# A second Strassen product for the sums of squares, with the order of the first three partial products changed

## The chip, the cores and the metric

The kernel runs on one core of a Trainium2 chip. The metric is the device time of one execution in microseconds. Three runs of the kernel before gave 296.48, 296.61 and 296.74, median 296.61. TensorE multiplies 128x128 stationary tiles with moving tiles of up to 512 columns and writes to the eight banks of PSUM; VectorE and ScalarE work element by element; SyncE (SP) starts the transfers (DMA).

## The reference

All arrays are float32. B = 1024, N = 2048, D = O = 512.

```
sum_emb     = x @ emb                      # x: 1024 x 2048, emb: 2048 x 512
sum_sq      = (x * x) @ (emb * emb)
interaction = 0.5 * (sum_emb * sum_emb - sum_sq)
h           = relu(interaction @ mlp1_w.T + mlp1_b)      # 512 x 512
out         = (x @ linear_w.T + linear_b) + (h @ mlp2_w.T + mlp2_b)
```

So there are two large products over the 2048 features: x with emb and linear_w side by side (1024 columns of results), and the squares of x with the squares of emb (512 columns of results). Two small layers follow.

## The kernel before

Everything is held transposed: the 128 partitions are features (or results), x is the moving operand with 512 samples a tile, the weights are the stationary operand in tiles of 128 columns. float32 is computed in three passes: each operand is split into hi (a rounded copy in the format fp32r, made mostly by ScalarE) and lo (the operand minus hi, made by VectorE), and each product tile is three matmuls, hi hi, hi lo and lo hi. The hi and lo parts of the current step lie in rings of three slots (RING), `mov_hi`, `mov_lo` for x and `sta_hi`, `sta_lo` for weights.

**First stage, 28 steps.** x with emb and linear_w is done by Strassen's scheme in the form of Winograd: x is cut into four quarters A11, A12, A21, A22 (half of the features by half of the samples), the weights into four blocks, and seven products PA, PB, PC, PE_, PD, PF, PG are made of quarters or sums of quarters, 4 steps each; a step is 256 features, four stationary tiles of 128 columns, and so 24 matmuls. Each product accumulates in a set of four banks (`BANK_SET`: 0 is banks 0 to 3, 1 is banks 4 to 7). The order is that of the numbers given in line 18: PA (set 0), PB (set 1), PC (set 1), PE_ (0), PD (1), PF (0), PG (0). Where a product ends, ScalarE or VectorE evicts its banks, VectorE after PB, PD and PF (`evict`, L535), ScalarE after the others (L405). VectorE also makes the sums of quarters (`combine_x`, L484) and of weight blocks (`combine_w`, L505), and the lo parts (`rest_w` L520, `rest_x` L526); ScalarE makes the hi parts (`leading`, L387). Each engine runs its queue strictly in the order written. ScalarE's hi parts of step n wait until TensorE has done step n - 3 (`step_done`).

**Second stage, 16 steps.** The squares are multiplied plainly, 128 features a step, all eight banks at once, 24 matmuls a step, 384 in all. ScalarE squares each x tile and each emb tile twice, once to a float32 tile and once straight to the hi part (`squares`, L428); VectorE subtracts (L589, L532). SP loads each x tile and emb tile again, four steps ahead (`load_q`, L233).

**Tail.** VectorE subtracts the banks from the squares of the sums (L607), ScalarE and VectorE split the result (u_hi L473, u_lo L612), and TensorE runs the two layers (L359, `mlp_bank`), 96 and 108 matmuls, with ScalarE's relu (L477, L479) and VectorE's last sum (L624) between and behind.

SP's queue (L195 to L255) is also strictly in order; before the weights of step n it waits until the lo parts of step n - 3 are made (L204).

Of the kernel before, what the change touches and what calls it, by code (L numbers as in the profile page):

```python
# [10 lines left out]
P = 128  # L11
# [6 lines left out]
PA, PB, PC, PE_, PD, PF, PG = range(7)  # L18
# [12 lines left out]
RING = 3  # L31


def build(nc, xT, emb, linT, w1T, w2T, bias, outT):
# [12 lines left out]
    with ExitStack() as ctx:  # L47
# [4 lines left out]
        RING_AT, X_AT, SIG_AT, WRAW_AT, TAU_AT, S_AT, LIN_AT = 0, 48, 112, 128, 152, 168, 184  # L52
        base = (nc.sbuf_base + 31) // 32 * 32
# [6 lines left out]

        mov_hi = at("mov_hi", [P, RING * 2, NB], RING_AT, F32R)
        mov_lo = at("mov_lo", [P, RING * 2, NB], RING_AT + 12, F32R)
        sta_hi = at("sta_hi", [P, RING * 2, NB], RING_AT + 24, F32R)
        sta_lo = at("sta_lo", [P, RING * 2, NB], RING_AT + 36, F32R)
        x = at("x", [P, 32, NB], X_AT)
        sig = at("sig", [P, 8, NB], SIG_AT)
        w_raw = at("w_raw", [P, RING * 4, NB], WRAW_AT)
# [28 lines left out]
        xq_loaded = [sem(f"xq_loaded{i}") for i in range(4)]  # L96
        eq_loaded = [sem(f"eq_loaded{i}") for i in range(4)]
# [14 lines left out]
        x_sq_ready = sem("x_sq_ready")  # L112
        e_sq_ready = sem("e_sq_ready")

# [4 lines left out]
        q_summed = sem("q_summed")  # L119
# [15 lines left out]
        def slot(n):  # L135
            return n % RING * 2

# [13 lines left out]
        def w_part(n, op):  # L151
            at_ = n % RING * 4 + op * 2
            return w_raw[:, at_:at_ + 2, :]
# [19 lines left out]
        def xq_raw(k):  # L173
            return x[:, k % 4 * 2:k % 4 * 2 + 2, :]

        def xq_sq(k):
            return x[:, 8 + k % 4 * 2:8 + k % 4 * 2 + 2, :]

        def eq_raw(k):
            return sig[:, k % 4, :]  # L180

        def eq_sq(k):
            return sig[:, 4 + k % 4, :]

        def acts(i):

            return sum(4 for p in (PA, PC, PE_, PG) if p <= i)

        def dves(i):
            return sum(4 for p in (PB, PD, PF) if p <= i)  # L190
# [4 lines left out]
        def _(sp):  # L195
# [18 lines left out]


            sp.dma_start(x[:, A11 * 8, :], xT[0, :, 0:NB]).then_inc(x0_loaded[0], 16)
            sp.dma_start(w_raw[:, 0, NH:], linT[0, :, 0:NH]).then_inc(l0_loaded, 16)
            sp.dma_start(w_raw[:, 1, 0:NH], emb[1, :, 0:NH]).then_inc(w0_loaded, 16)  # L218
            for n in range(1, SL_STEPS):
                i, j = divmod(n, STEPS)  # L220
                if i == PA:
                    load_x(A11, j)
                if i == PB:
                    load_x(A12, j)
# [8 lines left out]
            def load_q(k):  # L233
                if k == 0:
                    sp.wait_ge(x_lo_ready, PD * STEPS + STEPS - 1)
                if k >= 4:
                    sp.wait_ge(x_hi_ready, SL_STEPS + k - 4)
                sp.dma_start(xq_raw(k), xT[k, :, :].rearrange("p (a n) -> p a n", a=2)).then_inc(xq_loaded[k % 4], 16)
                if k >= 4:
                    sp.wait_ge(w_hi_ready, SL_STEPS + k - 4)  # L240
                sp.dma_start(eq_raw(k), emb[k, :, :]).then_inc(eq_loaded[k % 4], 16)

            for k in range(4):
                load_q(k)
            sp.wait_ge(w_lo_ready, SL_STEPS - 1)
            sp.dma_start(w_raw[:, 0:DT, :], w1T.rearrange("t p n -> p t n")).then_inc(w1_loaded, 16)
            sp.dma_start(w_raw[:, DT:2 * DT, :], w2T.rearrange("t p n -> p t n")).then_inc(w2_loaded, 16)
            for k in range(4, KT):
                load_q(k)
# [8 lines left out]
        def _(pe):  # L258
# [4 lines left out]
            def three(bank, st, d, mt, start=False, stop=False, skip=False):  # L263
                product(bank, sta_hi, st, d, mov_hi, mt, start, skip=skip)
                product(bank, sta_hi, st, d, mov_lo, mt, skip=skip)
                return product(bank, sta_lo, st, d, mov_hi, mt, False, stop, skip=skip)
# [5 lines left out]

            for t in range(2):
                pe.wait_ge(x0_hi_ready, t + 1)
                for d in range(DT):
                    pe.wait_ge(w0_hi_ready, 3 if t else 1 + d // 2)
                    product(d, sta_hi, t, d, mov_hi, t, start=t == 0)
                pe.wait_ge(w0_lo_ready, t + 1)
                for d in range(DT):
                    product(d, sta_lo, t, d, mov_hi, t)  # L280
                pe.wait_ge(x0_lo_ready, t + 1)
                for d in range(DT):
                    mm = product(d, sta_hi, t, d, mov_lo, t)
# [5 lines left out]
            for d in range(DT):  # L289
                for t in range(2):  # L290
                    product(d, sta_hi, slot(1) + t, d, mov_hi, slot(1) + t)
            pe.wait_ge(w_lo_ready, 1)
            for d in range(DT):
                for t in range(2):
                    product(d, sta_lo, slot(1) + t, d, mov_hi, slot(1) + t)
            pe.wait_ge(x_lo_ready, 1)
            for d in range(DT):
                for t in range(2):
                    mm = product(d, sta_hi, slot(1) + t, d, mov_lo, slot(1) + t)
            mm.then_inc(step_done, 1)  # L300

            for n in range(2, SL_STEPS):
# [5 lines left out]
                for d in range(DT):  # L308

                    if j == 0 and i in (PE_, PD, PF):  # L310
                        pe.wait_ge(act_evicted, acts({PE_: PA, PD: PC, PF: PE_}[i]) - DT + d + 1)
                    if j == 0 and i in (PC, PG):
                        pe.wait_ge(dve_evicted, dves(PB if i == PC else PF) - DT + d + 1)
                    for t in range(2):
                        mm = three(BANK_SET[i] * DT + d, slot(n) + t, d, slot(n) + t,
# [9 lines left out]
            def use_for_bank(h, d, k):  # L325
                n = SL_STEPS + k
                return three(h * DT + d, slot(n), d, slot(n) + h, start=k == 0, stop=k == KT - 1)

            def wait_q(k):
                pe.wait_ge(w_hi_ready, SL_STEPS + k)  # L330
                pe.wait_ge(x_hi_ready, SL_STEPS + k)
                pe.wait_ge(x_lo_ready, SL_STEPS + k)
                pe.wait_ge(w_lo_ready, SL_STEPS + k)

            for k in range(KT - 2):
                wait_q(k)
# [321 lines left out]
```

## Time and profile before

| | us |
|---|---|
| median of three runs | 296.61 |
| the profiled execution | 296.16 |
| its span | 294.4 |
| TensorE busy | 289.0 |
| VectorE busy | 166.3 |
| ScalarE busy | 135.7 |

The span goes from the first to the last instruction of the profiled execution; its own time is 1.8 us longer for what lies around it. Busy times are shares of the span in which an engine executes. Since matmuls overlap, the busy time of TensorE does not give its pace; the distance between the starts of two matmuls does. All moments below are counted from the start of the span.

### The profile page before, as it was taken

The numbers are of one execution on the slowest core, as the hardware profiler recorded it, in microseconds if no ns is written. First come the engines' busy times: TensorE is split into PE (matmuls) and PEld (weight loads), VectorE is DVE, ScalarE is ACT, GpSimd is POOL, SyncE is SP. The second block draws the span as 40 slices with busy tenths as digits, with TensorE's granted clock in tenths as the row PEclk, the third lists the DMA queues.
The fourth block names the chain that finished last, engine by engine and source line by source line (L and its number), as shares of the span: only waits on it lengthen the run. The fifth ranks groups of instructions, "written<-read, shape, count | busy, mean of one in ns | idle before, by whom it ended". The sixth has DMA issues, their size and how long they took to land.

```text
span 294.4 us, 3222 instructions
## 1 busy us (share of the span) xinstructions
PE 289.0 (98%) x1267; PEld 235.3 (80%) x1267; DVE 166.3 (56%) x173; ACT 135.7 (46%) x166; POOL 0.2 (0%) x4
## 2 busy tenths in 40 slices
PE   7999999999999999999999999999999999999996
PEld 3788877688888888888888888888888888888885
DVE  3656369999876787986732332635432439322332
ACT  3337534435535623623646846848546424544000
POOL 0000000000000000000000000000000000000000
PEclk9999999999999999999999999999999999999999
DMA  6999998242424654439385452543510000000222
GB/s 204 375 372 372 366 308 261 100 135 79 145 77 142 192 175 131 133 109 340 133 311 188 144 179 107 156 167 107 178 38 1 0 1 2 0 0 0 86 94 107
DMA packets 31103, 44.26 MB, mean 150 GB/s; under 512 B 2288, under 2 KB 20976, under 8 KB 31088
## 3 DMA queue, kind: packets, MB, share of 16 engines
q1 hardware_dynamic: 30656, 43.53, 44.0%
q10 hardware_dynamic: 432, 0.52, 0.6%
q8 instruction: 10, 0.16, 0.2%
q14 instruction: 5, 0.04, 0.0%
HBM read 41.95 MB, written 2.10 MB: 150 GB/s over the span
## 4 chain that ended last, share of the span: by engine, by line
PE 80%; DMA 9%; DVE 6%; SPq 3%; issue 1%; ACT 1%; DVEq 0%; ACTq 0%
PE psum L260 65%; PE psum L359 15%; DMA w_raw<-linT 9%; DVE sta_lo L523 2%; SPq L211 2%; DVE sig L489 1%; DVE mov_lo L532 1%; ACT sta_hi L395 1%; DVE lin L544 0%; DVE s L544 0%; DVE tau L518 0%; SPq L199 0%; SPq L227 0%; DVE lin L624 0%; SPq L218 0%
## 5 line engine op out<-in xcount | busy, mean ns | idle before, releaser
L260 PE MATMUL psum<-mov_hi,sta_hi 128*128 128x512 f32 x352 | 136.0, 392 | 1.3 <-DVE s L544 0.5
L260 PE MATMUL psum<-mov_hi,sta_lo 128*128 128x512 f32 x352 | 135.0, 389 | 0.0
L260 PE MATMUL psum<-mov_lo,sta_hi 128*128 128x512 f32 x352 | 134.9, 389 | 0.0
L260 PEld LDWEIGHTS psum<-mov_hi,sta_hi 128*128 128x128 f32 x352 | 65.9, 188 | 18.7 <-issue 1.6
L260 PEld LDWEIGHTS psum<-mov_hi,sta_lo 128*128 128x128 f32 x352 | 66.0, 188 | 14.2 <-DVE sta_lo L553 0.4
L260 PEld LDWEIGHTS psum<-mov_lo,sta_hi 128*128 128x128 f32 x352 | 66.1, 188 | 13.4
L395 ACT CAST sta_hi<-w_raw 128x1024 fp32r<-128x1024 f32 x19 | 20.0, 1052 | 49.8 <-PE psum L260 35.3
L532 DVE TENSOR_TENSOR mov_lo<-x,mov_hi 128x1024 fp32r<-128x1024 f32 x35 | 42.7, 1220 | 0.0
L589 DVE TENSOR_TENSOR sta_lo<-sig,sta_hi 128x512 fp32r<-128x512 f32 x16 | 11.1, 693 | 54.0 <-ACT sta_hi L440 54.0
L523 DVE TENSOR_TENSOR sta_lo<-w_raw,sta_hi 128x1024 fp32r<-128x1024 f32 x19 | 23.2, 1223 | 20.6 <-ACT sta_hi L395 20.6
L435 ACT ACTIVATE mov_hi<-x 128x1024 fp32r<-128x1024 f32 x16 | 17.0, 1060 | 30.8 <-PE psum L260 30.8
L403 ACT CAST mov_hi<-x 128x1024 fp32r<-128x1024 f32 x18 | 18.9, 1049 | 0.0
L395 ACT CAST sta_hi<-tau 128x1024 fp32r<-128x1024 f32 x8 | 8.4, 1053 | 22.2 <-PE psum L260 16.2
L433 ACT ACTIVATE x<-x 128x1024 f32<-128x1024 f32 x16 | 16.7, 1046 | 0.0
L624 DVE SCALAR_TENSOR_TENSOR lin<-psum,b_sb,lin 128x512 f32<-128x512 f32 (+1 forms) x9 | 6.2, 692 | 14.1 <-PE psum L359 14.1
L618 DVE TENSOR_TENSOR h_lo<-s,h_hi 128x512 fp32r<-128x512 f32 x8 | 5.5, 694 | 15.2 <-ACT h_hi L479 15.2
L359 PE MATMUL psum<-h_lo,w_hi 128*128 128x512 f32 (+1 forms) x36 | 13.2, 365 | 0.0
L359 PE MATMUL psum<-h_hi,w_lo 128*128 128x512 f32 (+1 forms) x36 | 13.2, 365 | 0.0
L359 PE MATMUL psum<-h_hi,w_hi 128*128 128x512 f32 (+1 forms) x36 | 13.2, 365 | 0.0
L359 PE MATMUL psum<-u_hi,w_hi 128*128 128x512 f32 x32 | 12.4, 389 | 0.0
L359 PE MATMUL psum<-u_lo,w_hi 128*128 128x512 f32 x32 | 12.4, 389 | 0.0
L359 PE MATMUL psum<-u_hi,w_lo 128*128 128x512 f32 x32 | 12.4, 389 | 0.0
(49 smaller groups left out, 192.5 us busy)
## 6 DMA issues: line engine op xcount, KB each, us to landing
x<-xT SPq DMA_DIRECT2D x31, 512.0 KB, 7.3
w_raw<-emb SPq DMA_DIRECT2D x35, 256.0 KB, 3.3
w_raw<-linT SPq DMA_DIRECT2D x35, 256.0 KB, 4.2
sig<-emb SPq DMA_DIRECT2D x16, 256.0 KB, 3.4
outT<-lin SPq DMA_DIRECT2D x7, 256.0 KB, 2.0
w_raw<-w1T SPq DMA_DIRECT2D x1, 1024.0 KB, 5.3
w_raw<-w2T SPq DMA_DIRECT2D x1, 1024.0 KB, 7.5
x<-xT SPq DMA_DIRECT2D x1, 256.0 KB, 3.3
```

Source lines behind the costliest of these rows:

```text
L211: sp.dma_start(w_part(n, op)[:, :, c0:c0 + NH], src[k:k + 2, :, nh * NH:(nh + 1) * NH].rearrange("a p n -> p a n")).then_inc(w_loaded[n % ...
L260: return nc.tensor.matmul(psum[:, bank, :], sta[:, st, d * P:(d + 1) * P], mov[:, mt, :], start=start, stop=stop, skip_group_check=skip)
L359: mm = nc.tensor.matmul(psum[:, bank, c0:c1], w[:, d, o * P:(o + 1) * P], m[:, at_ + d, c0:c1], start=d == 0 and p == 0, stop=d == DT - 1 ...
L395: nc.scalar.copy(sta_hi[:, slot(n):slot(n) + 2, :], w_source(n)).then_inc(w_hi_ready, 1)
L403: nc.scalar.copy(mov_hi[:, slot(n):slot(n) + 2, :], x_source(n)).then_inc(x_hi_ready, 2 if n == 2 else 1)
L433: nc.scalar.activation(xq_sq(k), xq_raw(k), ACT.Square).then_inc(x_sq_ready, 1)
L435: nc.scalar.activation(mov_hi[:, slot(n):slot(n) + 2, :], xq_raw(k), ACT.Square).then_inc(x_hi_ready, 1)
L523: nc.vector.tensor_tensor(sta_lo[:, slot(n):slot(n) + 2, :], source, hi, ALU.subtract).then_inc(w_lo_ready, 1)
L532: nc.vector.tensor_tensor(mov_lo[:, slot(n):slot(n) + 2, :], source, hi, ALU.subtract).then_inc(x_lo_ready, 1)
L589: nc.vector.tensor_tensor(sta_lo[:, slot(n), :], eq_sq(k), sta_hi[:, slot(n), :].bitcast(F32), ALU.subtract).then_inc(w_lo_ready, 1)
L618: nc.vector.tensor_tensor(h_lo[:, j, :], s[:, j, :], h_hi[:, j, :].bitcast(F32), ALU.subtract).then_inc(hid_lo_ready, 1)
L624: nc.vector.scalar_tensor_tensor(out=lin[:, j, c0:c1], in0=psum[:, bank, c0:c1], scalar=b_sb[:, 2, o:o + 1], in1=lin[:, j, c0:c1], op0=ALU ...
```

## The change

The second stage becomes a Strassen product of its own: seven products QA, QB, QE, QC, QF, QD, QG of 4 steps, a step again 256 features but only two stationary tiles of 128 columns, so 12 matmuls a step and 28 x 12 = 336 in all. It uses only banks 4 to 7, a pair of them for each product in turn. x quarters and emb blocks are squared in place by ScalarE (`square_x`, `square_f`, `begin_z1`), partly during steps 20 to 27 of the first stage, partly among the first seven steps of the second; VectorE makes all the sums of squares, z1 to z4 of x and t1 to t4 of emb, and in addition the lo parts, which have rings of their own: four slots for x (`qm`), two for weights (`qs`, one serves two steps). A12 and A11, which the first stage overwrites, are loaded again in steps 19 to 26 (`load_again`); the four emb blocks are loaded from step 25 on (`load_f`). The results are added to or taken from the squares of the sums in s straight from the banks (`q_evict`), and the split of u happens among the steps where possible. ScalarE's eviction of PG moves from the end of the first stage to step 10 of the second. w1 and w2 are loaded after the last use of A11.

In the first stage the order becomes PB (set 1), PA (set 0), PC (set 1), so that the kernel begins with A12; ScalarE now evicts PB and VectorE PA. The rest of that order is as before. The rings are laid out by slot.

Constants and SP's queue:

```diff
-PA, PB, PC, PE_, PD, PF, PG = range(7)
+PB, PA, PC, PE_, PD, PF, PG = range(7)
+QA, QB, QE, QC, QF, QD, QG = range(7)
+U_ORDER = (0, 1, 6, 7, 2, 3, 4, 5)
+Q_STEPS = 7 * STEPS
+Q_RING = 4
+            def load_again(q, j, loaded):
+                sp.wait_ge(x_lo_ready, {A12: PD, A11: PF}[q] * STEPS + j)
...
+                if 19 <= n < 19 + STEPS:
+                    load_again(A12, n - 19, r12_loaded)
+                if 23 <= n < 23 + STEPS:
+                    load_again(A11, n - 23, r11_loaded)
+                if n == 25:
+                    sp.wait_ge(w_combined, w_combinings(PF * STEPS + STEPS - 1))
+                    load_f(f11, 0)
+                if n == 26:
+                    sp.wait_ge(w_combined, w_combinings(PG * STEPS + 1))
+                    load_f(f21, 2)
+            sp.wait_ge(w_combined, w_combinings(PG * STEPS + 3))
+            load_f(f12, 1)
             sp.wait_ge(w_lo_ready, SL_STEPS - 1)
...
+            load_f(f22, 3)
+            sp.wait_ge(qx_lo_ready, (QE + 1) * STEPS)
+            sp.wait_ge(z4_summed, STEPS)
+            sp.dma_start(w1_raw[:], w1T.rearrange("t p n -> p t n")).then_inc(w1_loaded, 16)
```

TensorE, first and second stage:

```diff
-                    if j == 0 and i in (PC, PG):
-                        pe.wait_ge(dve_evicted, dves(PB if i == PC else PF) - DT + d + 1)
+                    if j == 0 and i in (PC, PD):
+                        pe.wait_ge(act_evicted, acts({PC: PB, PD: PC}[i]) - DT + d + 1)
+                    if j == 0 and i in (PE_, PG):
+                        pe.wait_ge(dve_evicted, dves({PE_: PA, PG: PF}[i]) - DT + d + 1)
...
+            for m in range(Q_STEPS):
+                i, j = divmod(m, STEPS)
+                p = m // 2
+                pe.wait_ge(qw_hi_ready, p + 1)
+                pe.wait_ge(qx_hi_ready, m + 1)
+                pe.wait_ge(qw_lo_ready, p + 1)
+                pe.wait_ge(qx_lo_ready, m + 1)
+                for d in range(2):
...
+                    for t in range(2):
+                        mm = three(DT + i % 2 * 2 + d, qs_hi[p % 2], qs_lo[p % 2], m % 2 * 2 + t, d,
+                                   qm_hi[m % Q_RING], qm_lo[m % Q_RING], t,
...
             for h in range(H):
-                pe.wait_ge(u_hi_ready, (h + 1) * DT)
-                pe.wait_ge(u_lo_ready, (h + 1) * DT)
+                pe.wait_ge(u_hi_ready, BANKS if h else BANKS - 2)
+                pe.wait_ge(u_lo_ready, BANKS if h else BANKS - 2)
```

ScalarE:

```diff
+            def q_leading(m):
+                i, j = divmod(m, STEPS)
+                p, h = divmod(m, 2)
+                if h == 0:
+                    if p < 2:
+                        eng.wait_ge(step_done, SL_STEPS - 1)
+                    else:
+                        eng.wait_ge(q_step_done, 2 * (p - 1))
...
+                    if i in (QD, QG):
+                        nc.scalar.mul(qs_hi[p % 2][:], f_source(p), -1.0).then_inc(qw_hi_ready, 1)
+                    else:
+                        nc.scalar.copy(qs_hi[p % 2][:], f_source(p)).then_inc(qw_hi_ready, 1)
...
+                nc.scalar.copy(qm_hi[m % Q_RING][:], q_source(m)).then_inc(qx_hi_ready, 1)
...
+                if n in (20, 21):
+                    begin_z1(2 * (n - 20))
+                    begin_z1(2 * (n - 20) + 1)
+                if 22 <= n < 26:
+                    square_x(A21, n - 22)
+                if n in (23, 24):
+                    square_x(A12, n - 23)
+                if 25 <= n:
+                    square_x(A11, n - 25)
+                if n in (26, 27):
+                    square_f(f11, 0, n - 26)
+            for m in range(Q_STEPS):
+                if m == 0:
+                    square_x(A22, 0)
+                q_leading(m)
+                if m == 0:
+                    square_x(A22, 1)
+                    square_x(A11, 3)
+                if m == 1:
+                    square_f(f21, 2, 0)
+                    square_x(A22, 2)
+                if m == 2:
+                    square_f(f12, 1, 0)
+                    square_x(A22, 3)
+                if m == 3:
+                    square_x(A12, 2)
+                    square_f(f22, 3, 0)
...
+                if m == 10:
+                    evict(PG)
+                if m == 12:
+                    square_sum(PF)
+                if m in (19, 24, 27):
+                    for b in range(2):
+                        u_leading({19: 0, 24: 2, 27: 4}[m] + b)
```

VectorE, with one of the eight sums and the loop of the second stage:

```diff
+            def q_rest_w(p):
+                dve.wait_ge(qw_hi_ready, p + 1)
+                hi = qs_hi[p % 2][:].bitcast(F32)
+                if p // 2 in (QD, QG):
+                    nc.vector.scalar_tensor_tensor(out=qs_lo[p % 2][:], in0=f_source(p), scalar=-1.0, in1=hi,
+                                                   op0=ALU.mult, op1=ALU.subtract).then_inc(qw_lo_ready, 1)
...
+            def q_rest_x(m):
+                dve.wait_ge(qx_hi_ready, m + 1)
+                nc.vector.tensor_tensor(qm_lo[m % Q_RING][:], q_source(m), qm_hi[m % Q_RING][:].bitcast(F32),
...
+            def sum_z1(j):
+                dve.wait_ge(z1_begun, j + 1)
+                dve.wait_ge(r_squared[A22], j + 1)
+                nc.vector.tensor_tensor(sig_part(j), sig_part(j), x_part(A22, j), ALU.add).then_inc(z1_summed, 1)
...
+            for m in range(Q_STEPS):
+                if 4 <= m < 4 + STEPS:
+                    sum_z1(m - 4)
+                if 4 <= m < 4 + STEPS:
+                    sum_z3(m - 4)
+                if 5 <= m < 5 + STEPS:
+                    sum_z2(m - 5)
+                if 13 <= m < 13 + STEPS:
+                    sum_z4(m - 13)
+                if m in (17, 18):
+                    sum_t4(m - 17)
+                if m in (4, 7):
+                    sum_t1(m // 7)
+                if m in (5, 8):
+                    sum_t2(m // 8)
+                if m in (13, 14):
+                    sum_t3(m - 13)
+                if m == 20:
+                    u_rest(0)
+                    u_rest(1)
+                if m == 25:
+                    u_rest(2)
+                    u_rest(3)
+                if m % 2 == 0:
+                    q_rest_w(m // 2)
+                q_rest_x(m)
+                i, j = divmod(m - 5, STEPS)
+                if i >= 0 and j < 2:
+                    q_evict(i, j)
+                if m == 20:
...
+                    nc.vector.tensor_tensor(w1_lo[:], w1_raw[:], w1_hi[:].bitcast(F32), ALU.subtract
+                                            ).then_inc(w1_lo_ready, 1)
```

## Rows read from the trace of the kernel before

**Rows 1.** The page, busy us (share of the span) and instructions of an engine.

```profile
PE 289.0 (98%) x1267; PEld 235.3 (80%) x1267; DVE 166.3 (56%) x173; ACT 135.7 (46%) x166; POOL 0.2 (0%) x4
```

**Rows 2.** The chain of waits: start us, us, what.

```profile
55.73 192.10 PE psum L260 x846
```

**Rows 3.** Timeline of TensorE around the second stage's start: start us, us, operation.

```profile
160.17 0.39 PE L260 MATMUL psum<-mov_lo,sta_hi 128*128 128x512 f32 x1
...
160.62 0.39 PE L260 MATMUL psum<-mov_hi,sta_hi 128*128 128x512 f32 x1
...
162.89 0.39 PE L260 MATMUL psum<-mov_lo,sta_hi 128*128 128x512 f32 x1
```

**Rows 4.** Windows: PE, PEld, DVE, ACT, POOL busy, granted clock, DMA share, GB/s.

```profile
50.00:75.00 25.00, 24.32 (x104) 19.08 (x104) 25.00 (x25) 12.05 (x14) 0.00 (x0) 1.00 0.38 128
...
175.00:200.00 25.00, 25.00 (x112) 20.72 (x111) 10.29 (x10) 15.11 (x19) 0.00 (x0) 1.00 0.43 143
```

**Rows 5.** Timeline of TensorE at the start of step 7 and in step 8.

```profile
44.40 0.47 PE L260 MATMUL psum<-mov_hi,sta_hi 128*128 128x512 f32 x1
...
49.70 0.39 PE L260 MATMUL psum<-mov_hi,sta_lo 128*128 128x512 f32 x1
50.62 0.47 PE L260 MATMUL psum<-mov_hi,sta_hi 128*128 128x512 f32 x1 [0.53 <-DVE s L544]
...
55.73 0.50 PE L260 MATMUL psum<-mov_hi,sta_hi 128*128 128x512 f32 x1
56.07 0.40 PE L260 MATMUL psum<-mov_lo,sta_hi 128*128 128x512 f32 x1
```

**Rows 6.** Timeline of VectorE, 42 to 63 us.

```profile
42.93 1.22 DVE L532 TENSOR_TENSOR mov_lo<-x,mov_hi 128x1024 fp32r<-128x1024 f32 x1
...
53.26 0.68 DVE L544 TENSOR_TENSOR lin<-lin,psum 128x512 f32<-128x512 f32 x1
53.85 1.22 DVE L532 TENSOR_TENSOR mov_lo<-sig,mov_hi 128x1024 fp32r<-128x1024 f32 x1
...
61.27 1.22 DVE L496 TENSOR_TENSOR sig<-sig,x 128x1024 f32<-128x1024 f32 x1
62.40 1.22 DVE L523 TENSOR_TENSOR sta_lo<-tau,sta_hi 128x1024 fp32r<-128x1024 f32 x1
```

**Rows 7.** Windows of 5 us, with the transfers' share and rate last.

```profile
105.00:110.00 5.00, 5.00 (x24) 4.14 (x23) 4.43 (x4) 2.01 (x2) 0.00 (x0) 1.00 0.63 191
...
135.00:140.00 5.00, 5.00 (x24) 4.13 (x23) 4.33 (x6) 1.56 (x2) 0.00 (x0) 1.00 1.01 396
```

**Rows 8.** Timeline of VectorE, 111 to 146 us.

```profile
111.60 1.23 DVE L518 TENSOR_TENSOR w_raw<-w_raw 128x1024 f32<-128x1024 f32 x1 [1.74 <-DMA w_raw<-linT]
...
117.30 1.22 DVE L532 TENSOR_TENSOR mov_lo<-x,mov_hi 128x1024 fp32r<-128x1024 f32 x1
...
145.59 1.23 DVE L523 TENSOR_TENSOR sta_lo<-w_raw,sta_hi 128x1024 fp32r<-128x1024 f32 x1 [1.68 <-ACT sta_hi L395]
```

**Rows 9.** Groups by line and shape: busy us, mean ns, idle before.

```profile
L532 DVE TENSOR_TENSOR mov_lo<-x,mov_hi 128x1024 fp32r<-128x1024 f32 x35 | 42.7, 1220 | 0.0
...
L624 DVE SCALAR_TENSOR_TENSOR lin<-psum,b_sb,lin 128x512 f32<-128x512 f32 x7 | 5.3, 751 | 12.5 <-PE psum L359 12.5
...
L594 DVE TENSOR_TENSOR w_lo<-w_raw,w_hi 128x2048 fp32r<-128x2048 f32 x1 | 2.3, 2285 | 0.0
...
L561 DVE CAST mov_hi<-x 128x1024 fp32r<-128x1024 f32 x1 | 0.7, 687 | 0.0
```

**Rows 10.** Timeline of ScalarE, step 27's hi parts.

```profile
144.50 1.05 ACT L395 CAST sta_hi<-w_raw 128x1024 fp32r<-128x1024 f32 x1 [2.48 <-PE psum L260]
145.45 1.05 ACT L403 CAST mov_hi<-x 128x1024 fp32r<-128x1024 f32 x1
```

**Rows 11.** Timeline of TensorE, the warm-up matmuls.

```profile
1.18 3.17 PE L270 MATMUL psum<-zeros 128*128 128x512 bf16 x7 [1.18 <-DVE zeros L547]
```

More of the change, by code:

```diff
@@ L171, in w_combinings, with q_source, f_source, f_half @@
             return sum(m // STEPS in (PC, PE_, PF, PG) for m in range(n + 1))
[L173 to L183, printed above, removed]
+        def q_source(m):
+            i, j = divmod(m, STEPS)
+            return sig_part(j) if i == QC else x_part({QA: A11, QB: A12, QE: A11, QF: A21, QD: A12, QG: A22}[i], j)
+        def f_source(p):
+            i, h = divmod(p, 2)
+            return {QA: f11, QB: f21, QE: f11, QC: t1, QF: f12, QD: f22, QG: f21}[i][:, 4 * h:4 * h + 4, :]
+        def f_half(f, h):
+            return f[:, 4 * h:4 * h + 4, :]
         def acts(i):
-            return sum(4 for p in (PA, PC, PE_, PG) if p <= i)
+            return sum(4 for p in (PB, PC, PE_, PG) if p <= i)
         def dves(i):
-            return sum(4 for p in (PB, PD, PF) if p <= i)
+            return sum(4 for p in (PA, PD, PF) if p <= i)
         block = ctx.enter_context(nc.Block())
@@ L261, in product, with three @@
                                         start=start, stop=stop, skip_group_check=skip)
[L263 to L266, printed above, removed]
+            def three(bank, s_hi, s_lo, st, d, m_hi, m_lo, mt, start=False, stop=False, skip=False):
+                product(bank, s_hi, st, d, m_hi, mt, start, skip=skip)
+                product(bank, s_hi, st, d, m_lo, mt, skip=skip)
+                return product(bank, s_lo, st, d, m_hi, mt, False, stop, skip=skip)
             pe.wait_ge(zeros_ready, 1)
@@ L290, in _ @@
                 for t in range(2):
-                    product(d, sta_hi, slot(1) + t, d, mov_hi, slot(1) + t)
+                    product(SET + d, sta_hi[1], t, d, mov_hi[1], t)
             pe.wait_ge(w_lo_ready, 1)
@@ L294, in _ @@
                 for t in range(2):
-                    product(d, sta_lo, slot(1) + t, d, mov_hi, slot(1) + t)
+                    product(SET + d, sta_lo[1], t, d, mov_hi[1], t)
             pe.wait_ge(x_lo_ready, 1)
@@ L298, in _ @@
                 for t in range(2):
-                    mm = product(d, sta_hi, slot(1) + t, d, mov_lo, slot(1) + t)
+                    mm = product(SET + d, sta_hi[1], t, d, mov_lo[1], t)
             mm.then_inc(step_done, 1)
@@ L394, in leading @@
                     eng.wait_ge(w_loaded[n % RING], w_landed(n))
[L395 removed]
+                nc.scalar.copy(sta_hi[n % RING][:], w_source(n)).then_inc(w_hi_ready, 1)
                 if n == 1:
@@ new lines, in sum_t2, with sum_t3 @@
+            def sum_t2(h):
+                dve.wait_ge(f_squared[3], h + 1)
+                dve.wait_ge(t1_ready, h + 1)
+                dve.wait_ge(qw_lo_ready, h + 1)
+                nc.vector.tensor_tensor(f_half(f11, h), f_half(f22, h), f_half(t1, h), ALU.subtract
+                                        ).then_inc(t2_ready, 1)
+            def sum_t3(h):
+                nc.vector.tensor_tensor(f_half(f12, h), f_half(f12, h), f_half(f22, h), ALU.subtract
+                                        ).then_inc(t3_ready, 1)
@@ new lines, in sum_z4, with sum_t4 @@
+            def sum_z4(j):
+                dve.wait_ge(z2_summed, j + 1)
+                dve.wait_ge(qx_lo_ready, STEPS + j + 1)
+                nc.vector.tensor_tensor(x_part(A12, j), x_part(A12, j), x_part(A11, j), ALU.add).then_inc(z4_summed, 1)
+            def sum_t4(h):
+                dve.wait_ge(t2_ready, h + 1)
+                dve.wait_ge(qw_lo_ready, 2 * QB + h + 1)
+                nc.vector.tensor_tensor(f_half(f21, h), f_half(f21, h), f_half(f11, h), ALU.add).then_inc(t4_summed, 1)
```

381 lines of the change are left out of this document (224 added, 157 removed).

## The prediction, made before the changed kernel was run

> **What bounds the kernel now.** I read the page first, then the chain of waits, the timelines of single engines, the groups by line, and the windows. TensorE is busy 289.0 of 294.4 us, VectorE 166.3 [rows 1]. The chain confirms it: from 55.73 to 247.83 us it is one piece of 846 matmuls of line 260 [rows 2]; the layers' matmuls follow. Their pace: 12 matmuls from 160.17 to 162.89 us, 2.72 us, 0.2267 each [rows 3]. A first-stage step (24 matmuls) therefore takes 5.44 us; the first stage ends, and the squares begin, at 160.62 us [rows 3]. The squares are 384 matmuls, 87.04 us, to 247.66, which fits the chain's 247.83. Any matmul that goes is a gain, as long as the feeding engines keep up. In the squares they do so easily now: from 175 to 200 us VectorE is busy 10.3 of 25, ScalarE 15.1 [rows 4]. From 50 to 75 us VectorE is busy all 25 us, the picture of what happens when it makes sums [rows 4].
>
> **Matmuls removed.** The second product has 28 steps of 12 matmuls: 336 x 0.2267 = 76.16 us, so 10.88 us less. With nothing else changed that would be the gain.
>
> **First stage.** Before, product PC follows PB in the same four banks, so its first matmul waits for VectorE's evictions: the last matmul of step 7 starts at 49.70, the next at 50.62; three more banks wait in the same way, the fourth until 55.73, when only 18 of the step's 24 matmuls have been started [rows 5]. Undelayed, step 8 starts at 49.93 and step 9 at 55.37. As it was, the second matmul of the fourth bank's six starts at 56.07 [rows 5] and step 9 at 56.07 + 5 x 0.2267 = 57.20. The new order PB, PA, PC changes banks between PA and PC, and evictions of PA are needed only four steps later: 1.83 us less. What is late next is mov_lo of step 9: VectorE starts it at 53.85, and a matmul starts 1.47 us after such a start (42.93 to 44.40) [rows 5, 6], so 55.32: just in time. Bounds: 0 (VectorE becomes late in its place) to 1.83; I take 1.83, for both rows are direct. The loads of steps 0 to 7 only swap halves of equal size.
>
> **Reloads.** SP now issues 512 KB of x in each of steps 19 to 26 between the weight loads, and the halves of the emb blocks f11, f21, f12, f22 after. Its new waits are all for events at or before the ones that load_w waits for anyway. Where weights are 1 MB a step (20 to 23) the traffic becomes 1.5 MB per 5.44 us, 276 GB/s; the DMA share was 0.63 at 191 GB/s [rows 7], so some 0.9. The latest weights are now those summed at 111.60 us after a wait of 1.74 [rows 8]; the mov_lo behind them (117.30, in time for a matmul at 118.77) is used at 160.62 - 7 x 5.44 = 122.54. Slack 3.8 us, while 512 KB more at the 396 GB/s of rows 7 is 1.3 us. Cost 0; without that cover up to 2 us.
>
> **Second product, the instructions.** Per step VectorE makes one mov_lo, every second step one sta_lo, both 128x1024: 1.22 us each [rows 9], 1.135 from start to start when back to back (61.27 to 62.40) [rows 6]. New are 16 sums of x squares (z1 to z4) and 8 of emb squares (t1 to t4). The trace has sums of this shape: L496 at 61.27 and L518 at 111.60, again 1.22 us [rows 6, 8]. That is 28 + 14 + 24 = 66 such instructions, 74.9 us; 12 evictions at 0.60 pitch (53.26 to 53.85), 7.2 [rows 6]; four u_lo of the same width, 2.4; w1_lo, 2.3 [rows 9]. Sum 86.8 us in the loop against 76.16 of TensorE. Before, VectorE had 16 x (1.135 + 0.60) + 2 x 2.3 = 32 us here. VectorE becomes the bound, and the question is how much of its work lies ahead of the matmuls.
>
> **The walk.** Time 0 is the start of the second product. Latencies: TensorE's step end to ScalarE's start 0.20 (144.30, three steps ahead of 160.62, to 144.50), ScalarE's start to VectorE's 1.09 (144.50 to 145.59), ScalarE's pitch 0.95 [rows 3, 8, 10], VectorE's start to TensorE's 1.47.
> ScalarE cannot write the first sta_hi before step 26 is done, since it takes that step's ring slot: -5.44 + 0.20 = -5.24. Then in its written order: sta_hi 0, mov_hi 0, squares of A22 1 and A11 3, mov_hi 1, f21, A22 2, sta_hi 1, mov_hi 2, f12, A22 3, mov_hi 3: eleven pitches, so mov_hi 3 starts at 5.21. VectorE waits for each in order: mov_lo 3 at 6.30. TensorE runs steps 0 to 3 unhindered to 10.88. But VectorE has made no sum yet. Its queue from 7.44 on:
> - step 4: z1, z3, t1, sta_lo, mov_lo. mov_lo starts at 7.44 + 4 x 1.135 = 11.98, TensorE's step at 13.45 (wanted 10.88).
> - step 5: z1, z3, z2, t2, mov_lo: 17.65, step at 19.12. Then an eviction.
> - step 6: z1, z3, z2, sta_lo, mov_lo: 23.93, step at 25.40. Eviction.
> - step 7: z1, z3, z2, t1, mov_lo: 30.20, step at 31.67.
> - step 8: z2, t2, sta_lo, mov_lo: 34.74, step at 36.21, wanted 8 x 2.72 = 21.76. Late by 14.45 us.
>
> From step 9 VectorE is ahead, and the ring holds it: sta_hi of an even step waits for the end of the step three before. Step 9 starts at 39.01 (a restart costs 0.08 more, as 55.73 to 56.07 is longer than the pace), ends 41.73; sta_lo for step 12 starts at 41.73 + 0.20 + 1.09 = 43.02. Up to mov_lo of step 14 lie eight instructions (sta_lo 12, mov_lo 12, z4, t3, mov_lo 13, z4, t3, sta_lo 14) and an eviction: 52.70, step 14 at 54.17 instead of 52.61. In the same way step 16 loses 0.6, step 18 (t4, t4, evictions) 0.75, step 21 (behind w1_lo) 0.3, others 0.1 each with the restarts; together 3.93 with step 14. From step 23 on VectorE has room. The product ends at 76.16 + 14.45 + 3.93 = 94.54 us, against 87.04: **+7.50**.
> Unseen: a 128x1024 scalar_tensor_tensor (the four negated sta_lo). Nearest row, its 128x512 form from PSUM: 0.75 for the 0.68 of a tensor_tensor [rows 6, 9]. Bounds 0 and, at twice that excess, 0.15 each: 0 to 0.6; I take 0, as only one of the four stands where VectorE is late.
>
> **Behind it.** TensorE's first layer needs six u tiles, all made by 90.4; the last two, after the eviction of QG at 94.8, are ready by 97, and are used at 94.5 + 10.9. w2 is used a further 10.9 later. The tail is unchanged: 0.
>
> **Sum.** -1.83 + 7.50 = +5.67 us on the profiled execution's 296.16 (span 294.4): 301.83. The median of the runs is 296.61, 0.45 above that execution; so 302.2.
>
> **Rivals.**
> *The clock falls.* The granted clock is 1.00 in the windows [rows 4, 7], but no idle time of TensorE exceeded 0.6 us behind 16 us. Now there are two of 3.6 us (21.84 to 25.40, 28.12 to 31.67) in 25 us of half-idle work. The pace of the 1.2 GHz level is seen in the warm-ups: 7 of 512 columns in 3.17 us, about 0.42 from start to start [rows 11], so a step takes 5.1. VectorE's lateness hides most of it while steps come every 5 to 6 us: step 7 from 31.67 ends at 36.8, 0.6 after step 8 could start; step 8 slow as well adds 2.4. Time 302.8 to 305.2. Chance 0.2.
> The Trainium skill, "TensorE: Matmul & The Clock Gate", section "Why this matters for your kernels", says that an idle gap between bursts of matmuls takes the clock down a level; by that rule the time is this rival's, and no row here shows such a gap, so the rule has no support or contradiction yet.
> *Weights come late behind the reloads.* Up to 2 us in steps 21 to 23: 303 to 304.2. Against it the 3.8 us of slack. Chance 0.07.
> *The sums are cheap (other side).* VectorE can do 1024 f32 in 0.69 us: a copy did [rows 9]. If the sums ran at that, 0.60 pitch, 16 sums before step 8 give back 8.6 us and the later loss of 3.9 goes: +7.5 - 12.5 - 1.83 = -6.8, 289.8. It decides from a pitch of about 0.85. Against it, every two-input row here has 1.22. Chance 0.05.
> *It comes out even.* Break-even needs a lateness of 12.7 instead of 18.4 us, that is sums begun by 1.7 instead of 7.44; ScalarE's eleven pitches forbid it. Chance 0.03.
>
> **How the numbers follow.** The walk as it stands 0.65. A change of 0.2% (0.6 us) is about what can be told here from none. Faster 0.05, same 0.03, slower 0.92. Range: down to 300.5, where latencies and waits are 1.7 us shorter than walked; up to 305, for the clock and late weights.
>
> **What would show it.** VectorE's group of 128x1024 sums at 1.22 us; VectorE back to back for some 28 us from 7 us into the second product, with no sum before; TensorE's steps 4 to 8 there started by mov_lo, gaps of about 2.6, 2.9, 3.5, 3.5, 1.7 us; no wait at PC's first matmul; granted clock 1.00. I am wrong if that stretch shows TensorE near full, if ScalarE or a DMA ends those gaps, or if matmuls there come 0.42 apart.

## The result: 5.7 us slower, and the profile after

Four runs of the changed kernel gave 301.79 to 302.48 us, median 302.25; the kernel before stands at 296.55 with its fourth run. The ratio is 1.0193, 95% interval 1.0175 to 1.0211: slower by 1.9%. The prediction was 302.2. The profiled execution took 302.48 us with a span of 300.7, against 296.16 and 294.4.

The page of the changed kernel: busy us of each engine, then the busy tenths of TensorE, VectorE and ScalarE and the granted clock in 40 slices of 7.5 us.

```profile
PE 282.3 (94%) x1219; PEld 227.7 (76%) x1219; DVE 215.8 (72%) x213; ACT 153.9 (51%) x172; POOL 0.2 (0%) x4
...
PE   6999999999999999999999667599899999999996
...
DVE  2746379999966879849334999989999994522222
ACT  3437524537246277676649953087366661644000
...
PEclk9999999999999999999999988799999999999999
```

TensorE's 48 matmuls are gone (1219 instructions for 1267), yet TensorE shows a hole in slices 23 to 26, from about 165 to 196 us. VectorE, 166.3 us busy before [rows 1], has 215.8 now and is full or nearly so from slice 23 to 33. The clock row dips in slices 24 to 26, in the hole.

The waits of TensorE in the second product, from its timeline (start us, us, operation, idle before and what ended it). The product begins at 159.45 us.

```profile
159.45 0.39 PE L322 MATMUL psum<-qm_hi,qs_hi 128*128 128x512 f32 x1
...
172.88 0.47 PE L322 MATMUL psum<-qm_hi,qs_hi 128*128 128x512 f32 x1 [2.39 <-DVE qm_lo L715]
...
178.45 0.66 PE L322 MATMUL psum<-qm_hi,qs_hi 128*128 128x512 f32 x1 [2.59 <-DVE qm_lo L715]
178.91 0.63 PE L322 MATMUL psum<-qm_lo,qs_hi 128*128 128x512 f32 x1
...
184.72 0.47 PE L322 MATMUL psum<-qm_hi,qs_hi 128*128 128x512 f32 x1 [1.71 <-DVE qm_lo L715]
...
191.00 0.47 PE L322 MATMUL psum<-qm_hi,qs_hi 128*128 128x512 f32 x1 [3.29 <-DVE qm_lo L715]
...
195.65 0.47 PE L322 MATMUL psum<-qm_hi,qs_hi 128*128 128x512 f32 x1 [0.24 <-DVE qm_lo L715]
...
213.53 0.47 PE L322 MATMUL psum<-qm_hi,qs_hi 128*128 128x512 f32 x1 [1.29 <-DVE qm_lo L715]
...
219.91 0.47 PE L322 MATMUL psum<-qm_hi,qs_hi 128*128 128x512 f32 x1 [0.54 <-DVE qm_lo L715]
...
226.08 0.47 PE L322 MATMUL psum<-qm_hi,qs_hi 128*128 128x512 f32 x1 [0.48 <-DVE qm_lo L715]
...
253.94 0.39 PE L423 MATMUL psum<-u_hi,w_hi 128*128 128x512 f32 x1
```

The first five waits, each ended by a lo part of VectorE, stand ahead of steps 4 to 8. Three shorter ones follow ahead of steps 14, 16 and 18. From 159.45 to the first layer's matmul at 253.94 the product takes 94.49 us; before, the squares took 87.04 [rows 3].

VectorE's timeline shows why:

```profile
165.73 1.23 DVE L715 TENSOR_TENSOR qm_lo<-x,qm_hi 128x1024 fp32r<-128x1024 f32 x1 [1.44 <-ACT qm_hi L561]
166.87 1.22 DVE L803 TENSOR_TENSOR sig<-sig,x 128x1024 f32<-128x1024 f32 x1
168.00 1.22 DVE L808 TENSOR_TENSOR x<-x 128x1024 f32<-128x1024 f32 x1
169.14 1.22 DVE L785 TENSOR_TENSOR t<-f,f 128x1024 f32<-128x1024 f32 x1
170.28 1.22 DVE L711 TENSOR_TENSOR qs_lo<-f,qs_hi 128x1024 fp32r<-128x1024 f32 x1
171.41 1.22 DVE L715 TENSOR_TENSOR qm_lo<-x,qm_hi 128x1024 fp32r<-128x1024 f32 x1
172.55 1.22 DVE L803 TENSOR_TENSOR sig<-sig,x 128x1024 f32<-128x1024 f32 x1
...
194.18 2.35 DVE L715 TENSOR_TENSOR qm_lo<-x,qm_hi 128x1024 fp32r<-128x1024 f32 x2
```

Up to 165.73 it had waited for ScalarE's mov_hi (named qm_hi here); the first sum, z1, starts at 166.87, 7.42 us into the product. From there on VectorE does not stop before 200 us, behind the lo part of step 10 (those of steps 8 and 9 are the pair at 194.18): sum, sum, sum, lo, lo, and so on, 1.135 us each as before [rows 6]. Step 4 of TensorE starts 1.47 us after the lo part at 171.41, and step 8 1.47 us after the one at 194.18.

### The profile page after: what moved, and what is told of

It is laid out like the page before. It is cut to its first block and busy times, and to the rows that moved or that the text cites. A ratio compares the mean times of both kernels' runs of the same rounds, so it can differ in the third digit from the quotient of the medians.

```text
span 300.7 us, 3214 instructions
## 1 busy us (share of the span) xinstructions
PE 282.3 (94%) x1219; PEld 227.7 (76%) x1219; DVE 215.8 (72%) x213; ACT 153.9 (51%) x172; POOL 0.2 (0%) x4
## 5 line engine op out<-in xcount | busy, mean ns | idle before, releaser
L322 PE MATMUL psum<-mov_hi,sta_hi 128*128 128x512 f32 x224 | 85.6, 391 | 1.6 <-ACT sta_hi L569 0.8
L322 PE MATMUL psum<-mov_hi,sta_lo 128*128 128x512 f32 x224 | 85.2, 390 | 0.0
L322 PE MATMUL psum<-mov_lo,sta_hi 128*128 128x512 f32 x224 | 85.0, 389 | 0.0
L322 PE MATMUL psum<-qm_hi,qs_hi 128*128 128x512 f32 x112 | 45.7, 408 | 12.6 <-DVE qm_lo L715 12.5
L322 PEld LDWEIGHTS psum<-mov_hi,sta_hi 128*128 128x128 f32 x224 | 41.9, 188 | 12.2 <-issue 1.3
L322 PEld LDWEIGHTS psum<-mov_lo,sta_hi 128*128 128x128 f32 x224 | 42.0, 188 | 8.7
L322 PE MATMUL psum<-qm_hi,qs_lo 128*128 128x512 f32 x112 | 44.9, 401 | 0.0
L322 PE MATMUL psum<-qm_lo,qs_hi 128*128 128x512 f32 x112 | 44.9, 401 | 0.0
L715 DVE TENSOR_TENSOR qm_lo<-x,qm_hi 128x1024 fp32r<-128x1024 f32 x24 | 29.1, 1216 | 3.4 <-ACT qm_hi L561 3.4
L561 ACT CAST qm_hi<-x 128x1024 fp32r<-128x1024 f32 x24 | 24.4, 1043 | 0.0
L711 DVE TENSOR_TENSOR qs_lo<-f,qs_hi 128x1024 fp32r<-128x1024 f32 x8 | 9.7, 1217 | 10.1 <-ACT qs_hi L550 10.1
```

The source lines that it names most:

```text
L322: return nc.tensor.matmul(psum[:, bank, :], sta[:, st, d * P:(d + 1) * P], mov[:, mt, :], start=start, stop=stop, skip_group_check=skip)
L561: nc.scalar.copy(qm_hi[m % Q_RING][:], q_source(m)).then_inc(qx_hi_ready, 1)
L711: nc.vector.tensor_tensor(qs_lo[p % 2][:], f_source(p), hi, ALU.subtract).then_inc(qw_lo_ready, 1)
L715: nc.vector.tensor_tensor(qm_lo[m % Q_RING][:], q_source(m), qm_hi[m % Q_RING][:].bitcast(F32), ALU.subtract).then_inc(qx_lo_ready, 1)
```

## The experiments

Three theories were open. *The queue*: sums stand ahead of lo parts on VectorE, and begin late because of ScalarE's order. *The rings*: TensorE's own pace, through the rings and ScalarE's squares, holds the steps. *The clock*: part of the loss is TensorE at its lower level.

### Sums cut to a sliver

```diff
-                nc.vector.tensor_tensor(sig_part(j), sig_part(j), x_part(A22, j), ALU.add).then_inc(z1_summed, 1)
+                nc.vector.tensor_tensor(sig_part(j)[:, 0:1, 0:16], sig_part(j)[:, 0:1, 0:16], x_part(A22, j)[:, 0:1, 0:16], ALU.add).then_inc(z1_summed, 1)
```

and likewise for z2, z3, z4, t2, t3, t4.

> The changed kernel with 22 of its 24 sums of squares (all but the two t1) cut to 16 columns, so the sums are left out of the computation. Theory (VectorE's queue: the sums stand ahead of the lo parts that the matmuls wait for, and together with them are more than the matmuls): the second product becomes bound by TensorE again, 76.2 us and about 1 us for the two t1 left, so 94.5 - 77.2 = 17.3 us less: 285.0. Rival 1 (the two-slot ring of the weights' hi parts, or ScalarE's chain of squares, holds steps 4 to 8): little change, above 297. Rival 2 (the fallen clock makes up part of the loss): it would show as a gain beyond 18.3 us, below 284.

Measured 286.12 us (ratio to before 0.9656, interval 0.964 to 0.9672), 16.1 us less than the changed kernel. Its product, read in the same way, lasts from 160.59 to 238.32, 77.73 us, where 77.2 was expected. Of the 1.1 us above the forecast 0.5 is the product. The rest is not in it; in this profiled execution, 0.7 us above its median, the first stage ended 1.1 us later than in the changed kernel's (160.59 for 159.45). TensorE waits for VectorE only once, 0.70 us ahead of step 4, and the granted clock is 1.000. The rings and ScalarE's chain, both left as they are, hold up nothing worth seeing, so the rival of the rings falls, and with a gain of less than 18.3 us so does a separate price of the clock. VectorE's sums are the cause. Whether their number or their place does it, this run cannot tell.

### The late sums alone

As above, but only z4, t3 and t4, the eight sums that stand behind step 12.

> The changed kernel with the eight sums that stand behind step 12 (z4, t3, t4) cut to 16 columns, so they are left out of the computation. Theory: steps 14, 16 and 18 come on time, only step 21 behind w1_lo and some restarts are left of the 3.9 us: 3.3 us less, 298.9, while steps 4 to 8 stay as they are. Rival (the later losses follow from the early ones): no change, 302.

Measured 299.19 us (0.9% above before, interval 1.0075 to 1.0105), 3.1 less than the changed kernel. Its product takes 90.82 us instead of 94.49. The early waits are still there, and behind step 8 the profile lists no wait of TensorE for VectorE any more. So the losses split nearly as walked: 3.7 us behind step 8 (walked 3.93), the rest in steps 4 to 8, and the rival, by which the later losses follow from the early ones, falls.

### ScalarE's squares early

```diff
             for m in range(Q_STEPS):
                 if m == 0:
-                    square_x(A22, 0)
+                    for k in range(4):
+                        square_x(A22, k)
+                    square_x(A11, 3)
+                    square_f(f12, 1, 0)
+                    square_f(f22, 3, 0)
                 q_leading(m)
```

The same calls go away behind steps 0 to 3; the other squares follow behind steps 2, 3 and 4.

> The changed kernel with ScalarE's squares of A22, A11 3, f12 and f22 moved ahead of the first hi part of the second product, into the 6 us in which ScalarE waits for step 26; VectorE's queue is as it was. Theory: mov_hi 3 comes at 1.2 instead of 5.2 us, so VectorE begins its sums at 3.6 instead of 7.4 us; step 4 is on time, step 8 late by 10.6 instead of 14.4 us: 3.9 us less, 298.4. Rival (VectorE's later work, after step 8, takes the gain back): 301 to 302.

Measured 299.70 us (1.0117, interval 1.0098 to 1.0135): 2.55 us less instead of 3.9. The product takes 92.23 us, 2.26 less. Three things are missing. The first is a slip in the expectation: the new order puts the square of f21 between mov_hi 2 and mov_hi 3, one more pitch of ScalarE, so that the first sum starts at 164.22, 4.3 us into the product (it began at 159.89), not 3.6. The second is 0.2 us that VectorE then waits for ScalarE ahead of the sta_lo of step 4. The third is the clock. TensorE's timeline of step 7 and the start of step 8:

```profile
188.55 0.77 PE L322 MATMUL psum<-qm_hi,qs_hi 128*128 128x512 f32 x1 [3.29 <-DVE qm_lo L709]
189.11 0.63 PE L322 MATMUL psum<-qm_lo,qs_hi 128*128 128x512 f32 x1
...
193.38 0.63 PE L322 MATMUL psum<-qm_hi,qs_lo 128*128 128x512 f32 x1
193.80 0.50 PE L322 MATMUL psum<-qm_hi,qs_hi 128*128 128x512 f32 x1
194.15 0.39 PE L322 MATMUL psum<-qm_lo,qs_hi 128*128 128x512 f32 x1
```

VectorE's timeline beside it has the lo part of step 8 here:

```profile
191.73 2.35 DVE L709 TENSOR_TENSOR qm_lo<-x,qm_hi 128x1024 fp32r<-128x1024 f32 x2
```

Step 7's matmuls come 0.43 us apart, the pace of the 1.2 GHz level, and the step takes 5.25 us. Step 8 could have started at 191.73 + 1.47 = 193.20 and starts at 193.80, without a wait for anyone: 0.6 us lost to the clock. Together that is 1.5 of the 1.6 us missing in the product.

### TensorE kept at work in the gaps

Does the clock cost the changed kernel something too? Extra matmuls of zeros, added to a bank that is being summed, fill part of the gaps ahead of steps 5, 6 and 7.

```diff
+                for _ in range({5: 10, 6: 13, 7: 13}.get(m, 0)):
+                    nc.tensor.matmul(psum[:, DT + 2, :], zeros[:, 0:P], zeros[:], start=False, stop=False,
+                                     skip_group_check=True)
                 pe.wait_ge(qw_hi_ready, p + 1)
```

> The changed kernel with 10, 13 and 13 extra matmuls of zeros ahead of steps 5, 6 and 7, added to a bank that is being summed, to keep TensorE at work in the gaps. Theory: the granted clock stays at 1.00 there, and the time does not change (302.2, within 0.3), for in the changed kernel the slow matmuls end before the next mov_lo is ready. Rival: the fallen clock costs time, and it goes: 299.5 to 301.5.

Measured 302.06 us (1.0186, interval 1.0171 to 1.0201, which overlaps the changed kernel's). In the profiled executions the granted clock is 1.000 instead of 0.989, and the product takes 94.48 us instead of 94.49. The clock fell in the changed kernel, and cost nothing there that these runs can tell.

The same in the kernel with the early squares:

> e4 (squares early on ScalarE) with the same extra matmuls as e7. In e4 step 7 ran wholly at the lower clock and step 8 started 0.6 us after its mov_lo allowed it. Theory: the clock stays up and 0.6 us are saved against e4's 299.7: 299.1. Rival: something else held step 8, 299.7.

Measured 299.34 us (1.0098, interval 1.0081 to 1.0115), 0.36 less than without; the two intervals overlap, so the times alone do not settle it. The product of the profiled execution bears the theory out: 91.60 us (158.73 to 250.33) instead of 92.23, and step 8 starts 33.31 us into it (192.04) instead of 33.91, 1.47 us behind its lo part again. That is the 0.6 us, from one execution of each. The windows show the clock of the one and of the other (PE, PEld, DVE, ACT and POOL busy, granted clock, DMA share, GB/s). Without the extra matmuls:

```profile
185.00:190.00 5.00, 1.71 (x6) 1.21 (x5) 5.00 (x5) 0.00 (x0) 0.00 (x0) 0.72 0.00 0
190.00:195.00 5.00, 5.00 (x15) 4.00 (x14) 4.68 (x5) 0.95 (x2) 0.00 (x0) 0.60 0.00 0
```

With them:

```profile
185.00:190.00 5.00, 4.51 (x21) 2.86 (x19) 5.00 (x5) 0.00 (x0) 0.00 (x0) 1.00 0.00 0
190.00:195.00 5.00, 3.31 (x15) 2.50 (x14) 5.00 (x6) 4.61 (x7) 0.00 (x0) 1.00 0.00 0
```

The second row of the first pair is a trap: TensorE is busy 5.00 of 5 us, but with 15 matmuls, at a granted clock of 0.60.

### The order of the first stage alone

The kernel before with `PB, PA, PC, PE_, PD, PF, PG = range(7)` and what follows from it: the first loads, the banks of steps 0 and 1, who evicts and who waits. The squares stay as they were.

> The kernel before with only the order of the first three products changed (PB, PA, PC). Theory: the wait at PC's first matmuls goes (1.83 us) but step 9 waits 0.67 us for its mov_lo instead: 295.4, 1.16 less. Rival: VectorE's lateness takes all of it, 296.5. Rival: the 0.67 us came from something else in the changed kernel, 294.7.

Measured 295.23 us against 296.39 (0.9956, interval 0.994 to 0.9971): 1.16 us less, the expected number. The interval, 294.6 to 295.5 us, rules out the first rival's 296.5, but not the second's 294.7; between that and the theory the trace decides. Of the two halves of the change this is the one that pays. VectorE's timeline shows what is late next:

```profile
49.38 1.22 DVE L517 TENSOR_TENSOR tau<-w_raw 128x1024 f32<-128x1024 f32 x1 [0.65 <-DMA w_raw<-linT]
...
54.58 1.22 DVE L531 TENSOR_TENSOR mov_lo<-sig,mov_hi 128x1024 fp32r<-128x1024 f32 x1
```

The weights of step 10 land 0.65 us after VectorE wants them, and everything in its queue behind them is late, mov_lo of step 9 by 0.7 us (54.58 for the 53.85 of [rows 6]). TensorE starts step 9 at 56.06, 1.48 us behind it. The changed kernel's trace has the same: a wait of 0.58 us for these weights, mov_lo at 54.53, step 9 at 56.01.

### The sums of emb squares on GpSimd

If VectorE is the bound and GpSimd idle, why not give it eight of the sums?

```diff
+        @block.gpsimd
+        def _(gp):
...
+            for h in range(2):
+                sum_t1(h)
+            for h in range(2):
+                sum_t2(h)
+            for h in range(2):
+                sum_t3(h)
+            for h in range(2):
+                sum_t4(h)
```

with the same four functions, `gp.wait_ge` for `dve.wait_ge` and `nc.gpsimd` for `nc.vector`, and no call of them left on VectorE.

> The changed kernel with the eight sums of emb squares (t1 to t4) made by GpSimd instead of VectorE. Theory: four of them leave VectorE's queue ahead of step 8 (late by 9.9 instead of 14.4 us) and the later four leave steps 14 to 18 (about 3.3 us): 294.4, if a sum on GpSimd costs VectorE nothing. Rival: the two engines hold each other up, so VectorE's instructions beside a sum of GpSimd take visibly longer than 1.22 us and the gain is halved or gone: 298 to 303.

Measured 309.34 us (1.0436, interval 1.0409 to 1.0463): slower than the changed kernel by 7.1 us, worse than the rival had it too. GpSimd's timeline and VectorE's beside it:

```profile
163.52 2.60 POOL L648 TENSOR_TENSOR t<-f,f 128x1024 f32<-128x1024 f32 x1 [163.08 <-ACT f L513]
173.00 5.55 POOL L648 TENSOR_TENSOR t<-f,f 128x1024 f32<-128x1024 f32 x1 [6.87 <-ACT f L513]
178.50 6.60 POOL L655 TENSOR_TENSOR f<-f,t 128x1024 f32<-128x1024 f32 x2
```

```profile
175.08 1.21 DVE L750 TENSOR_TENSOR qm_lo<-x,qm_hi 128x1024 fp32r<-128x1024 f32 x1
176.21 0.67 DVE L765 TENSOR_TENSOR s<-s,psum 128x512 f32<-128x512 f32 x1
176.81 2.81 DVE L820 TENSOR_TENSOR sig<-sig,x 128x1024 f32<-128x1024 f32 x1
179.55 3.35 DVE L825 TENSOR_TENSOR x<-x 128x1024 f32<-128x1024 f32 x1
182.83 3.37 DVE L832 TENSOR_TENSOR x<-x,sig 128x1024 f32<-128x1024 f32 x1
...
192.68 0.67 DVE L765 TENSOR_TENSOR s<-s,psum 128x512 f32<-128x512 f32 x1
```

Up to 176.8 us it is GpSimd that pays: its sum from 173.00 on takes 5.55 us, while VectorE's instructions beside it keep their 1.21. From then on GpSimd makes its sums one after another, at 3.3 us each, and each instruction of VectorE with two SBUF operands takes 2.8 to 3.4 us instead of 1.22; the eviction, one operand in PSUM, keeps its 0.67. Seven of VectorE's instructions between 176.81 and 199.31 are stretched so, five of them by over 2 us, and one gap of TensorE grows to 13.5 us. The Trainium skill, "SBUF — State Buffer", section "Who interferes with whom", says that a VectorE instruction with two SBUF inputs contends with a GpSimd instruction that reads SBUF, because its second input comes through the read interface that the two share, and that one with at most one SBUF input does not. The trace agrees: 3.35 for 1.22 us, and 0.67 for the one with a PSUM input.

### Both queues rewritten: 286.3 us

```diff
+            QUEUE = {
+                0: (((z1, 0), (z3, 0), (z1, 1), (z3, 1), (z1, 2), (z3, 2), (z1, 3)), ((z3, 3),)),
+                3: (((sum_t1, 0),), ()),
+                4: (((z2, 0),), ()),
+                5: (((sum_t2, 0),), ((z2, 1), (ev, QA, 0))),
+                6: ((), ((ev, QA, 1),)),
+                7: (((sum_t1, 1),), ()),
+                9: (((sum_t2, 1),), ((z2, 2),)),
+                10: ((), ((z2, 3), (ev, QB, 0), (ev, QB, 1))),
+                12: ((), ((z4, 0),)),
+                13: ((), ((ev, QE, 0), (ev, QE, 1))),
+                14: ((), ((sum_t3, 0),)),
+                16: ((), ((sum_t3, 1),)),
+                17: ((), ((ev, QC, 0), (ev, QC, 1))),
+                19: ((), ((z4, 1),)),
+                20: ((), ((z4, 2),)),
+                21: ((), ((ev, QF, 0), (ev, QF, 1), (z4, 3))),
+                22: ((), ((sum_t4, 0),)),
+                24: ((), ((sum_t4, 1),)),
+                25: ((), ((ev, QD, 0), (ev, QD, 1))),
+                27: ((), tuple((u_rest, k) for k in range(4)) + ((sub_w1,),)),
+            }
```

Each step has what VectorE does before its lo parts and behind them; ScalarE's squares are those of the early version, and its first four u_hi and w1_hi move behind step 27. Every instruction of the changed kernel is still there.

> As e4, and VectorE's queue is rewritten: z1 0 to 3 and z3 0 to 2 before the first lo part, while VectorE has nothing to do (from 12.7 us ahead of the second product), the other sums one or two at a time behind lo parts that are ahead, evictions and the split of u later. Theory: of 86.8 us of VectorE's work some 10 lie ahead of the product, so 77 remain against 76.2: TensorE's steps 0 to 10 run without a gap, and some 5 us are lost behind step 20 (t4, then the split of u and w1_lo): 289, between 287 and 291, faster than the kernel before. Rival (VectorE stays the bound at its full sum of 86.8 plus waits): 297 to 300.

Measured 286.27 us (0.9656, interval 0.9641 to 0.9671): 16 us faster than the changed kernel and 10.1 faster than the one before (296.39 beside this run). The product takes 78.39 us (159.79 to 238.18). VectorE's timeline in the time in which it idled before:

```profile
145.90 1.22 DVE L683 TENSOR_TENSOR mov_lo<-x,mov_hi 128x1024 fp32r<-128x1024 f32 x1
148.63 1.22 DVE L797 TENSOR_TENSOR sig<-sig,x 128x1024 f32<-128x1024 f32 x1 [1.52 <-ACT x L509]
149.77 1.22 DVE L802 TENSOR_TENSOR x<-x 128x1024 f32<-128x1024 f32 x1
...
155.45 1.22 DVE L797 TENSOR_TENSOR sig<-sig,x 128x1024 f32<-128x1024 f32 x1
156.59 1.22 DVE L705 TENSOR_TENSOR qs_lo<-f,qs_hi 128x1024 fp32r<-128x1024 f32 x1
```

Seven sums are made before the first lo part of the product. TensorE is left with two waits of 0.2 to 0.5 us and one of 0.68 at the end, for u_lo. The expectation had 5 us of loss there: it counted all of the late work as waits, but with the lo parts of steps 23 to 27 made ahead, the product's last steps cover the split of u and w1_lo but for those 0.68 us. No run has VectorE's new order with ScalarE's old one, so the shares of the two are not shown beyond the 2.3 us that the early squares gave alone.

## Why the prediction was right, and where it was not

The time, the direction and the mechanism of the second product came as forecast. The first stage was mis-sized, the clock fell against the forecast, and that the median was hit so closely is in part luck.

- **Matmuls removed, -10.88 us.** 48 instructions fewer, pace of 0.2267 us unchanged where nothing waits. Right.
- **VectorE's sums.** A sum takes 1.22 us, back to back 1.135. Right. The negated sta_lo, whose price no row showed, takes 1.22 too: the lower bound, as taken.
- **The walk.** Steps 4 to 8 start 13.43, 19.00, 25.27, 31.55 and 36.20 us into the product; walked were 13.45, 19.12, 25.40, 31.67 and 36.21. The whole is 94.49 against 94.54. The idle times ahead of them were 2.39, 2.59, 1.71, 3.29 and 0.24 us, where about 2.6, 2.9, 3.5, 3.5 and 1.7 were named: the third and the fifth are shorter because the steps before them, 5 and 7, ran slow, which moved no start. That ScalarE's order makes the first sum late, and the queue then does the rest, was shown by the cut sums, by the early squares and by the two rewritten queues. The later losses, walked at 3.93 us, gave back 3.67 when their sums were cut.
- **First stage, -1.83 us: mis-sized.** The wait at PC's first matmul is gone, but step 9 waited for mov_lo. The gain was 1.17 us in the changed kernel's profile (the stage ends at 159.45 for 160.62 [rows 3]) and 1.16 in the median of the order alone. The step that failed is "just in time": 53.85 + 1.47 = 55.32 left 0.05 us to 55.37, and took the landing of step 10's weights in one execution for fixed. It moves: of nine profiled executions with the new order VectorE waits for these weights in eight, 0.2 to 0.7 us. In the ninth, the early squares with filled gaps, it does not; its first stage ends at 158.73, within 0.1 us of the forecast (160.62 - 1.83 = 158.79). In the one trace of the kernel before they were there in time, at 48.65. Whether the new order makes them land later, or chance does, is not shown.
- **The clock: 1.00 forecast, not so.** The prediction had named matmuls 0.42 apart as a sign of being wrong, and the sign came, 0.43. The clock fell twice in steps 5 to 7, behind idle times of 2.6 and 3.3 us (steps 5 and 7 above; the row at 178.91 has 0.63 us for the 0.39 of a matmul). So the rival's mechanism came true without its price. Its working had 0.6 us left over from a slow step 7, and more from a slow step 8; the filled gaps showed that all of it was hidden here, where the clock fell only in the midst of step 7 and was back for step 8, and 0.6 us not in the version with early squares, where a whole step 7 ran slow. The rule named from the Trainium skill, "TensorE: Matmul & The Clock Gate", section "Why this matters for your kernels", is thus borne out in the clock; the time that the prediction worked out for this rival did not come. What a fallen clock costs is read from whether the next step waits for something else.
- **Reloads at no cost.** Weights in steps 20 to 27 were never what TensorE waited for. Right, though by the absence of waits, not by an experiment, and with less to spare than it looks. The prediction looked at the weights that VectorE waited 1.74 us for [rows 8]; this wait is 1.49 us now. A longer one is new, ahead of the weights of step 26:

```profile
133.97 1.23 DVE L677 TENSOR_TENSOR w_raw<-w_raw,tau 128x1024 f32<-128x1024 f32 x1 [3.51 <-DMA w_raw<-linT]
...
138.04 1.22 DVE L689 TENSOR_TENSOR mov_lo<-x,mov_hi 128x1024 fp32r<-128x1024 f32 x1
```

It is there, with 2.5 to 3.6 us, in all eight profiled executions with the reloads, and not in the kernel before or with the order alone. The mov_lo behind it, at 138.04, serves a matmul from 139.51 on and is used at 159.45 - 3 x 5.44 = 143.13: 3.6 us of slack are left.
- **The tail.** Six u tiles were ready, TensorE went on without a gap (253.94), and the span ends 46.8 us later, 46.7 before. Right.

The sum: 1.17 us gained in the first stage, 7.45 lost in the second, 6.3 us in the span (294.4 to 300.7). The median rose by 5.7 only, because the changed kernel's profiled execution lay 0.23 us above its median and that of the kernel before 0.39 below its own. The hit to 0.05 us is luck to that extent: the first stage was priced 0.66 us too good, and the place of the two profiled executions among their runs made up for it. (The prediction's own sum, 296.61 + 5.67, is 302.28; it wrote 302.2.)

## What to carry to other kernels

Before fewer matmuls are bought with more element-wise work, add up the other engine's work in that stretch, instruction by instruction at the back-to-back pitch, and then walk its queue: here 86.8 us against 76.2 warned that the product could lose, and the walk said how much it would. That most of the loss came from the sums' place and not from their number, the reordered queues showed: with the same 86.8 us of work the product takes 78.39 us, since some of it is done ahead. An engine that feeds in strict order should make what is needed later only behind what is needed next, and should spend the time in which it waits for a ring on work whose inputs are there: the same instructions in another order went from 302.3 to 286.3 us. Work for GpSimd is not free if VectorE has two SBUF operands at that time.

## What the runs showed of the hardware that was not expected

- Beside sums on GpSimd, VectorE's two-operand instructions of 128x1024 took 3.35 us instead of 1.22, and GpSimd's own 3.3 us instead of the 2.60 of its first, beside which VectorE mostly waited.
- The granted clock fell in the midst of a step (at 192.2 us, 1.2 us after matmuls had resumed) as well as ahead of one, so the place of the slow matmuls does not show which gap brought it.
- The end of the first stage moved between 158.73 and 160.59 us among eight executions whose first stage is the same. Waits for the lo parts of steps 7 and 9 make some of it. In three of the eight (the early squares, the late sums cut, both queues rewritten) step 9 does not wait, and instead some matmuls between about 7 and 10 us come 0.43 us apart, the pace of the 1.2 GHz level. A single profile is no ground for a margin of 0.05 us.
